# Delta stage: VectorE's block transposes for N and T, the solve's first part ahead of the attention masks, K's tokens turned ahead of V's silu

### What does this kernel compute?

```python
q, k = l2norm(silu(conv(x @ q_w))), l2norm(silu(conv(x @ k_w)))
v = silu(conv(x @ v_w))
kb = k * beta
attn = where(tri_strict, -(kb @ k.T), 0)          # N, one 32x32 matrix for each chunk and head
for i in range(1, 32):                            # the solve: T = (I - N)^-1
    row = attn[..., i, :]
    attn = attn.at[..., i, :].set(where(col < i, row + row @ attn, row))
attn = attn + eye
u, w = attn @ (v * beta), attn @ kb
def step(S, (q, k, u, w)):                        # 16 chunks, one after the other
    u = u - w @ S
    o = q @ S + where(tri_incl, q @ k.T, 0) @ u
    return S + k.T @ u, o
```

### Which lines change?

N goes from n_tok to n_lane by one VectorE transpose, which turns each block of 32 partitions by 32 elements; the DRAM scratch and its twelve DMAs are gone. T goes back by two VectorE transposes, one for each half of its columns, the first placed inside the last part of the solve, the second after it; the column matmuls and two ScalarE copies are gone. On VectorE the order is now: N's masks, weight scaling, transpose, V's convolution, the 8x8 blocks of the solve, the attention masks, the rest of the solve. TensorE turns K's tokens after V's convolution and before V's silu, V's after it; ScalarE copies each in two instructions instead of four. Counts of warm-up transposes change with it.

```diff
-            return (t_tok[:, :, :, half * HC:(half + 1) * HC].rearrange("k s (t g) i -> k (s t) g i", g=HS),
-                    bank[T_BANK[half]][:, :].rearrange("k (i g n) -> k n g i", i=HC, g=HS))
+            cols = slice(half * HC, (half + 1) * HC)
+            return (t_tok[:, :, :, cols].rearrange("k s (t g) i -> k i g (s t)", g=HS),
+                    t_lane[:, :, cols].rearrange("p k i -> p i k"))
...
-                lanes = n_scratch.rearrange("(c g n) i j -> c i g n j", c=CT, g=HS)
-                for pair in range(2):
-                    gs = slice(2 * pair, 2 * pair + 2)
-                    sp.wait_ge(S["n_ready"], 2 * pair + 2)
-                    for c in range(CT):
-                        sp.dma_start(lanes[c, :, gs, :, :].rearrange("i g n j -> i (g n) j"),
-                                     n_tok[chunk_rows(c), gs, :, :].rearrange("i g n j -> i (g n) j")).then_inc(S[f"n_stored{c}"], 16)
-                sp.wait_ge(S["qkv_psum"], NT)
-                for c in range(CT):
-                    sp.wait_ge(S[f"n_stored{c}"], 16 * 2)
-                    sp.dma_start(n_lane[chunk_rows(c), :, :].rearrange("l i j -> l (i j)"),
-                                 n_scratch[chunk_rows(c), :, :].rearrange("l i j -> l (i j)")).then_inc(S["n_loaded"], 16)
...
+                def copy_tokens(to, name, first):
+                    for i in range(2):
+                        act.wait_ge(S["tok_psum"], first + i + 1)
+                        nc.scalar.copy(to[:, 2 * i:2 * i + 2, :], bank[TURN[i]][:, :].rearrange(
+                            "p (s d) -> p s d", s=2)).then_inc(S[name], 1)
...
+                copy_tokens(k_tok, "k_tok", 0)
                 nc.scalar.preload_act_table_set("silu_and_others")
                 for j in range(2 * KD, NT):
                     silu(j)
                 nc.scalar.preload_act_table_set("natural_log_exp_and_others")
-                for st in range(ST):
-                    act.wait_ge(S["tok_psum"], st + 1)
-                    nc.scalar.copy(k_tok[:, st, :], bank[TURN[st % 2]][:, 0:D]).then_inc(S["k_tok"], 1)
-                    nc.scalar.copy(v_tok[:, st, :], bank[TURN[st % 2]][:, D:2 * D]).then_inc(S["v_tok"], 1)
+                copy_tokens(v_tok, "v_tok", 2)
...
-                for half in range(2):
-                    act.wait_ge(S["t_psum"], half + 1)
-                    nc.scalar.copy(*t_half(half)).then_inc(S["t_tok"], 1)
...
-                for which in (1, 0):
+
+                def gram_out(which):
...
-                    if which:
-                        convolve(4)
+
+                gram_out(1)
                 dve.wait_ge(S["out_loaded"], 16)
                 dve.wait_ge(S["norm_w_loaded"], 16 * HS)
                 nc.vector.tensor_scalar(w_o[:, :, :], w_o[:, :, :], o_norm[:, 0:1], None, ALU.mult).then_inc(S["w_o_ready"], 1)
+                dve.wait_ge(S["n_ready"], HS)
+                dve.wait_ge(S["qkv_psum"], NT)
+                nc.vector.transpose(n_lane.rearrange("p i j -> p j i"),
+                                    n_tok[:, :, :, :].rearrange("p g n j -> p j (g n)")).then_inc(S["n_lanes"], 1)
+                convolve(4)
 
                 steps = Count(dve, S["solve"])
-                dve.wait_ge(S["n_loaded"], 16 * CT)
+                dve.wait_ge(S["n_lanes"], 1)
...
+                gram_out(0)
...
+                        dve.wait_ge(S["tok_psum"], ST)
+                        nc.vector.transpose(*t_half(0)).then_inc(S["t_tok"], 1)
...
-                dve.wait_ge(S["t_psum"], 2)
+                steps.wait()
+                dve.wait_ge(S["solve_pool"], 2 * POOL_STEPS)
+                nc.vector.transpose(*t_half(1)).then_inc(S["t_tok"], 1)
                 dve.wait_ge(S["gate_rows"], 1)
+                dve.wait_ge(S["t_tok"], 2)
...
+                def tokens(t0, name, count):
+                    pe.wait_ge(S[name], count)
+                    for st in range(ST):
+                        for j in range(KD):
+                            at = (st % 2 * KD + j) * P
+                            ins = nc.tensor.transpose(bank[TURN[st // 2]][:, at:at + P],
+                                                      feat[:, t0 + j, st * P:(st + 1) * P], ident[:, :])
+                        if st % 2:
+                            ins.then_inc(S["tok_psum"], 1)
+
                 for pair in range(2):
 
                     pe.wait_ge(S["n_ready"], 2 * pair + 2)
                     for hh in range(KD):
                         gram(0, pair, hh)
-                        warm_up(nc, STAT_T, ident, 6)
+                        if not pair:
+                            warm_up(nc, STAT_T, ident, 4)
+                tokens(KD, "conv_done", NT)
+                warm_up(nc, STAT_T, ident, 8)
                 pe.wait_ge(S["row_step"], 5)
                 warm_up(nc, STAT_T, ident, 10)
-                pe.wait_ge(S["v_feat"], KD)
-                for st in range(ST):
-                    if st >= 2:
-                        warm_up(nc, STAT_T, ident, 6)
-                        pe.wait_ge(S["v_tok"], st - 1)
-                    for j in range(2 * KD):
-                        ins = nc.tensor.transpose(bank[TURN[st % 2]][:, j * P:(j + 1) * P],
-                                                  feat[:, KD + j, st * P:(st + 1) * P], ident[:, :])
-                    ins.then_inc(S["tok_psum"], 1)
-
-
+                pe.wait_ge(S["k_tok"], 2)
+                tokens(2 * KD, "v_feat", KD)
...
-                def columns(half):
-                    for i in range(HC):
-                        for c in range(CT):
-                            rows = chunk_rows(c)
-                            ins = nc.tensor.matmul(bank[T_BANK[half]][rows, i * C:(i + 1) * C], t_lane[rows, :, half * HC + i],
-                                                   ident[rows, rows], start=True, stop=True, skip_group_check=True)
-                        if half == 0 and i % 4 == 3:
-                            warm_up(nc, bank[0], ident, 3)
-                    ins.then_inc(S["t_psum"], 1)
-
-                pe.wait_ge(S["solve"], DIAGONAL)
-                columns(0)
-                warm_up(nc, bank[0], ident, 24)
-                for left, n in ((2, 6), (1, 4), (0, 0)):
-                    pe.wait_ge(S["solve"], SOLVE - left)
+                for count, n in ((2, 10), (8, 10), (QC, 10), (2 * (QC - 1), 10), (2 * QC, 16), (2 * QC + 2, 12),
+                                 (DIAGONAL, 24), (SOLVE - 6, 24), (SOLVE - 2, 8), (SOLVE - 1, 4)):
+                    pe.wait_ge(S["solve"], count)
                     warm_up(nc, bank[0], ident, n)
-                pe.wait_ge(S["solve_pool"], 2 * POOL_STEPS)
-                columns(1)
-                warm_up(nc, bank[0], ident, 10)
```

More of the change, by code:

```diff
@@ L1189, in moe_phase, with delta_phase @@
         m.end_phase()
-def delta_phase(nc, bank, consts, prm, weights, n_scratch, norm, next_norm):
+def delta_phase(nc, bank, consts, prm, weights, norm, next_norm):
     ident, x, eps = consts["ident"], consts["x"], consts["eps"]
@@ L1278, in delta_phase @@
             "rq_rows", "v_part", "g_rq", "lam_ready", "lam_mask", "tok_psum", "k_tok", "v_tok", "lam_absk", "lk_ready", "vn_ready", "vg_ready", "gram_psum", "attn_psum",
-            "n_ready", "attn_ready", "n_stored0", "n_stored1", "n_stored2", "n_stored3", "n_loaded",
-            "solve", "solve_pool", "t_psum", "t_tok", "wu_psum", "wu",
+            "n_ready", "attn_ready", "n_lanes",
+            "solve", "solve_pool", "t_tok", "wu_psum", "wu",
             "mq_psum", "m_ready", "q_ready", "ku_psum", "ku_ready", "au_psum", "m_s0", "m_s1", "state0",
@@ L1289, in delta_phase @@
         STAT, STAT_T = bank[0], bank[1]
-        T_BANK = (4, 5)
         GRAM = (2, 3, 4, 5)
@@ L1448, in _ @@
                 nc.gpsimd.tensor_tensor(lam_absk[:, :, :], lam[:, :, :], absk[:, :, :], ALU.mult).then_inc(S["lam_absk"], 1)
-                pool.wait_ge(S["k_tok"], ST)
+                pool.wait_ge(S["k_tok"], 2)
                 nc.gpsimd.tensor_tensor(heads(tok[:, LK_AT, :, :]), heads(k_tok), per_head(lam[:, :, :]),
                                         ALU.mult).then_inc(S["lk_ready"], 1)
-                pool.wait_ge(S["v_tok"], ST)
+                pool.wait_ge(S["v_tok"], 2)
                 pool.wait_ge(S["lam_absk"], 1)
@@ L1846, in _ @@
                     ins.then_inc(S["rows_psum"], 1)
-                warm_up(nc, bank[T_BANK[0]], ident, 14)
+                warm_up(nc, bank[4], ident, 14)
                 pe.wait_ge(S["gate_rows"], 1)
                 pe.wait_ge(S["rq_rows"], 1)
-                def columns(half):
-                    for i in range(HC):
-                        for c in range(CT):
-                            rows = chunk_rows(c)
-                            ins = nc.tensor.matmul(bank[T_BANK[half]][rows, i * C:(i + 1) * C], t_lane[rows, :, half * HC + i],
-                                                   ident[rows, rows], start=True, stop=True, skip_group_check=True)
```

(19 more changed lines are left out.)

### What did one profiled run look like?

One profiled execution on the slowest core, in us unless ns is written; L12 is line 12 of the kernel. 1 busy time (PEld: TensorE's weight loads), 2 busy tenths in 40 slices (PEclk: granted clock), 3 DMA queues, 4 the chain that ended last, 5 costly groups with the idle time before them and its releaser, 6 DMA issues. The chain is left out here.

```text
span 573.9 us, 11742 instructions; the slowest of 8 cores (556.8 to 573.9 us)
## 1 busy us (share of the span) xinstructions
PE 454.6 (79%) x5209; PEld 248.1 (43%) x5209; DVE 191.3 (33%) x304; ACT 166.1 (29%) x316; POOL 120.5 (21%) x159
## 2 busy tenths in 40 slices
PE   5987979999998995556988976676979997553885
PEld 5435435455653332112544565665755333111362
DVE  2649869998420000000026679311441000000001
ACT  1567978877111000001114560200222001000110
POOL 0005998886010000000003237000002000000000
PEclk9887867888878997777899997855988999777799
DMA  5860994525899999999953210006238999999995
GB/s 138 267 235 19 258 294 108 202 56 171 309 306 296 331 346 344 341 336 334 347 214 75 40 40 2 5 5 216 84 143 266 306 333 342 344 330 343 345 338 183
DMA packets 35651, 129.03 MB, mean 225 GB/s; under 512 B 10864, under 2 KB 13488, under 8 KB 22800
## 3 DMA queue, kind: packets, MB, share of 16 engines
q1 hardware_dynamic: 35600, 128.28, 68.2%
HBM read 126.10 MB, written 1.11 MB: 222 GB/s over the span
## 5 line engine op out<-in xcount | busy, mean ns | idle before, releaser
L1098 PE MATMUL psum<-expert_slot,moe_merged 128*1 128x512 f32 x512 | 70.6, 701 | 28.6 <-DMA expert_slot<-in_w 28.6
L1032 DVE COPY moe_hidden_t<-psum 128x32 f32<-128x32 f32 x16 | 3.5, 216 | 246.4 <-PE psum L1113 205.5
L174 PE MATMUL psum<-ident 128*128 128x128 f32 x481 | 72.9, 301 | 8.8 <-PEq L63 4.4
L982 ACT ACTIVATE moe_xln_then_hidden<-psum 128x1024 f32<-128x1024 f32 x16 | 16.4, 1024 | 211.7 <-PE psum L1098 191.9
L174 PEld LDWEIGHTS psum<-ident 128*128 128x128 f32 x481 | 58.9, 153 | 18.4 <-issue 14.1
L1119 PE MATMUL psum<-expert_slot,moe_hidden_t 128*1 128x256 f32 (+6 forms) x768 | 50.8, 417 | 17.0 <-DMA expert_slot<-in_w 16.2
L684 DVE TENSOR_TENSOR_SCAN ring<-ring,psum 128x1024 f32<-128x1024 f32 x23 | 51.5, 2272 | 3.9 <-PE psum L768 3.7
L768 PEld LDWEIGHTS psum<-ident,expert_slot 128*128 128x128 f32 x256 | 33.6, 161 | 34.9 <-issue 24.3
L1098 PEld LDWEIGHTS psum<-expert_slot,moe_merged 128*1 128x1 f32 x512 | 13.6, 93 | 77.2 <-issue 75.4
L768 PE MATMUL psum<-ident,expert_slot 128*128 128x128 f32 x256 | 41.9, 320 | 5.8 <-DVE expert_slot L349 3.6
L782 PE MATMUL psum<-ring,sel 128*64 128x512 f32 x128 | 40.7, 732 | 0.0
(11 more groups left out here) (254 smaller groups left out, 540.7 us busy)
## 6 DMA issues: line engine op xcount, KB each, us to landing
expert_slot<-in_w SPq DMA_DIRECT2D x42, 2048.0 KB, 29.1
moe_expert_slot<-in_w SPq DMA_DIRECT2D x8, 2048.0 KB, 25.5
expert_slot<-in_w SPq DMA_DIRECT2D x24, 512.0 KB, 13.2
c_rep<-bc_scratch SPq DMA_DIRECT2D x12, 128.0 KB, 4.6
expert_slot<-bc_scratch SPq DMA_DIRECT2D x10, 128.0 KB, 4.7
dbc_then_c_rep<-bc_scratch SPq DMA_DIRECT2D x10, 128.0 KB, 4.6
ring<-in_W_inT SPq DMA_DIRECT2D x2, 512.0 KB, 8.4
expert_slot<-expert_slot SPq DMA_DIRECT2D x8, 128.0 KB, 6.3
```

The lines of the kernel that those rows point to most:

```text
L174: nc.tensor.transpose(bank[:, 0:P], ident[:, :], ident[:, :])
L982: nc.scalar.activation(hid[:, :], pair, ACT.Gelu).then_inc(S["gelu"], 1)
L1098: ins = nc.tensor.matmul(h_banks[c][j * EQ:j * EQ + 1, :], merged[:, t, e:e + 1], weights.expert(layer, n, 0, j)[:, t, c * BANK:(c + 1) * ...
```

### How fast was the old version?

| what | before |
|---|---|
| time, median of 3 runs | 577.51 us (573.61 to 578.31) |
| the profiled execution's own time | 575.66 us |
| its span, slowest core | 573.9 us (cores 556.8 to 573.9) |
| busy over the span: PE, DVE, ACT, POOL | 79%, 33%, 29%, 21% |
| delta stage, DVE busy from 335 to 347, and from 347 to 360 | 11.31 of 12 us, 11.65 of 13 us |
| granted TensorE clock, 347 to 360 / 364 to 372 / 385 to 405 | 0.76 / 1.00 / 0.52 of full speed |
| DMA share of the 16 engines, 478 to 574 | 0.92 |

### What was predicted before the run?

The second expert layer's weight stream, begun after delta stage and routing, sets the end. Gains of 2.8 and 3.2 us, less 0.1 to 0.5, give 5.5 to 5.9; a little more off: 572.3 us, range 568.5 to 576.5.

### Faster or slower?

Faster: a run takes 1.2% less time than it did.

The changed kernel takes 568.01 us (median of 20 runs, 564.37 to 578.82); the kernel before takes 575.01 us (20 runs, 569.03 to 578.31). The ratio is 0.9884, 95% interval 0.9853 to 0.9915: faster by 6.7 us of 575, with an interval of 4.9 to 8.5 us. The ratio leaves out executions in which the cores of one die ran slower than the others, so it differs a little from the ratio of the two medians, which lie 7.0 us apart.

What follows compares the result with a forecast made beforehand.

Steps and rivals of the forecast that it cites:

- the gain passes through whole: The second expert layer's weight stream starts only after delta stage and routing, so time saved in the delta stage reaches the end.
- The solve's start: From N ready to the step behind the 8x8 blocks: reached at about 336.2 us instead of 339.03, 2.8 us gained.
- The DRAM round trip's wait: N ready at 324.4 but solve begun at 335.18, released by the last load; one VectorE transpose of about 1.2 replaces it.
- The added contention with GpSimd: V's late token copies contend more with the solve; only a little taken off the gain, together with strided transpose reads.
- K's earlier tokens: K's tokens, made ready earlier by the change, were claimed to be off the path; no cost was given.
- The solve's end: Products with T start at about 360.6 us instead of 363.82, after a VectorE transpose of about 0.7: 3.2 us gained.
- The time itself: Whole kernel at 572.3 us; chances: faster by over 1% 0.42, within 1% 0.51, slower by over 1% 0.07.
- the 0.8 us that the forecast took off in all: Deductions: T's first-half transpose inside the solve, 0.1 to 0.5 us, plus a little for contention and strided reads.
- The strongest rival: Transposes at a quarter of the assumed rate take back some 7 us, leaving 579 us or more; no separate chance given.

Runs made afterwards that it cites:

- second comparison: The kernel before and the changed kernel, both unedited, timed again side by side: changed 571.25 us against 578.01, ratio 0.9899.

### Why was the prediction wrong?

The prediction said 572.3 us, 5.2 less than the 577.5 of three runs, in a range of 568.5 to 576.5. Measured were 568.0 us, half a microsecond under the range, and a ratio of 0.9884. Its mechanism came true in the main; the step that failed is the level that it subtracted from, and one term of the gain was twice too large.

- **The main cause of the outcome** is that the delta stage's serial path got shorter at two places: from N ready (the end of N's mask multiplies) to the next expert layer's routing it takes 99.2 us instead of 104.4 (medians of eight cores, two executions of each kernel). The VectorE transposes of T bring 3.0 us of it (24.7 and 25.2 us from the solve's end to the first state before, 22.1 and 21.9 after); N's transpose with the new order brings 1.3 (22.2 us from N ready to the solve's last block, of 16x16, before, 20.9 after); the rest is under 1 us, half of it behind the first state, less than that stretch moves with no edit, and half because medians do not add up. With T's transposes alone the kernel ran at 0.9922 of before, with N's part alone at 0.9936. Both of these also carry the changed kernel's warm-up transposes beside the solve, which no run changes alone.
- **That the gain passes through whole**: right. Routing to the end took 145.6 and 145.9 us before, 145.8 and 147.7 after.
- **The solve's start, 2.8 us forecast: this term was too large.** At the mark that the forecast named, the step behind the 8x8 blocks, 0.9 us was measured (14.5 us from N ready before, 13.6 after), and 1.3 at the 16x16 block. The DRAM round trip's wait went as forecast, but N's transpose was priced like a multiply of the same size, at 1.2 us, and took 2.08. The added contention with GpSimd was taken as little and is about 1 us: without GpSimd's two token multiplies the stretch from N ready to the 16x16 block took 17.7 us, 3.2 less than in the changed kernel, while in the kernel before the same multiplies cost about 2.2 (7.85 us for the step that they meet; 5.66 without them in the changed kernel, 5.59 in the one core of the kernel before that they missed). K's tokens come early enough now to put GpSimd's first multiply beside the 8x8 blocks, where one VectorE multiply of 144 elements takes up to 2.06 us instead of 0.31. That K's earlier tokens would be off the path, as the prediction said, was false.
- **The solve's end, 3.2 us forecast**: nearly right. The wait from GpSimd's last addition to the products with T went from 4.38 to 1.58 us in the median core, 2.8 less; the strided transpose takes 1.21 us where 0.7 with its wait was assumed. The products themselves reached the first state matrix 1.3 us sooner and the state itself 0.8 us later from there; neither was forecast. With the column matmuls kept and N turned by VectorE the first of the two was 7.0 us, also under 7.97, so T's transposes do not explain it. The granted clock of this stretch was 0.92 to 0.93 in the median core before and 1.00 after, but cores of the kernel before at 1.00 took 7.1 to 8.6 us too, so the clock explains a part at most. The cause stays open.
- **The time itself: this step failed.** The forecast took 577.5, the median of three runs, for the time of the kernel before, and put nothing in its sum for how far that time moves. Over twenty runs in the same comparison before took 575.0, and in two later comparisons 578.0 and 568.0. The same kernel's granted clock in the Mamba stage, with no change of code there, is 0.77 to 0.81 of full speed in one execution, which lies between the chip's two levels of 1.2 and 2.4 GHz, and 0.94 to 1.00, near the upper level, in another, and the delta stage of the changed kernel begins at 317.2 or 310.1 us. This is more than the whole change. Of the 4.3 us between 572.3 and 568.0, 2.5 are the level (577.5 against 575.0); the other 1.8 are the gain, 7.0 us between the medians against 5.2. By the ratio the gain is 6.7, with 5.2 inside its interval of 4.9 to 8.5; in a second comparison, where both kernels ran at nearly the same clock (0.850 and 0.854 on average), it was 5.8.
- **Luck.** The forecast's 5.2 us of gain and the 5.2 us of the traces agree in part by chance: the solve's start brought 1.5 us less than its term and the solve's end 0.4 less; the 0.8 us that the forecast took off in all, and gains behind the start of the products that it did not name, made up for it.
- **The strongest rival**, transposes at a quarter of a multiply's rate (4.9 and 2.4 us), did not come: they run at 0.5 to 0.6 of it (2.08 us against 1.23 for 1024 elements, 1.21 against 0.64 for 512).

### What carries over to other kernels?

A layout change of 32x32 blocks between two VectorE steps is worth doing on VectorE when it removes a trip through DRAM or a matmul, copy and wait at the end of a serial path; price it by its access pattern, here contiguous at about the rate of a multiply and strided at somewhat over half of that. When an operand is made ready earlier, look at who consumes it and beside what it will now run: here an early GpSimd multiply held up the path that the change shortened. Forecast a ratio from the stage's stretches, put the absolute level on more than three runs, and look at the granted clock of every core before two executions are compared.

### What did the runs show of the hardware?

- VectorE's float32 transpose took 1.25 us for 1024 elements in each partition and 0.71 for 512 when both sides are contiguous, and 2.11 and 1.21 us with the kernel's own patterns (neighbouring elements 128 bytes apart on both sides for the first, 128 read and 512 written for the second). The Trainium skill ("Vector Engine (DVE) Microarchitecture Reference", section 3.8, "The reshape front-end and per-opcode configuration") has the transposing front end sustain one element per cycle per lane. At the 0.96 GHz that the Trainium skill gives the engine ("VectorE: DVE Perf Modes", Specifications) an estimate by that rule is 1.07 us for 1024; the contiguous runs agree, with about 0.2 us on top, and the strided ones take near twice that, so there the measurement decides.
- A VectorE multiply of two SBUF operands stood still while a GpSimd multiply of 1024 elements in each partition ran: 1.77 to 2.06 us instead of 0.31 in six of eight cores, beside a GpSimd instruction of 1.9 us, and 0.31 in all eight without that instruction. In the one core where it ran beside a reduction and multiplies with an operand in PSUM instead, these were not lengthened (0.36 and 1.41 us). The Trainium skill ("GPSIMD Engine Reference", section 1, Specifications) says that the two share SBUF interfaces and that VectorE contends with GpSimd when it has two SBUF inputs; the trace agrees.
- The granted TensorE clock in the Mamba stage between 60 and 180 us was 0.77 to 0.81 of full speed on all eight cores in the changed kernel's second profile, and 0.94 to 1.00 on all eight in its first, with the same instructions. In both profiles of the kernel before, cores 0, 1, 6 and 7 were at 0.78 to 0.81 and cores 2 to 5 at 0.94 to 1.00, so two cores of each die (0 to 3, 4 to 7) were at either. The Trainium skill ("TensorE: Matmul & The Clock Gate", Part 1) names a peak-current limit of 13/16 of the clock for a whole die. The 0.81 agrees with that size; the extent differs, as half a die was at it here, and there the measurement decides. Why one comparison met it on all cores and the other on none or on half was not found.
